# Two transformer-like blocks in one kernel: the finishing stage's first tiles of `x_in` and `o_in` loaded from within the delta stage

## The chip, the cores and the metric

The kernel runs on one core of one Trainium2 chip. The metric is the device time of one execution in microseconds (us), given as the median of several runs.

## The reference

The input is x of 8 x 1024 tokens with 128 features. It passes two blocks. What bears on this case is the second one:

```
xn = _layernorm(x)
x  = x + L1_attn(xn) + L1_ffn(xn)

# L1_attn, a delta rule: a state S goes through the sequence in chunks
mid   = U - W @ S.T
O     = Q @ S.T + (Q @ K.T * M) @ mid
S_new = S + mid.T @ K
o = o * rsqrt(mean(o * o, -1) + EPS) * rms_w
o = o.reshape(B, L, P) @ Wo

# L1_ffn, with a blockwise FP4 rounding of every operand
xq = fp4_quant_dequant(x);  h = silu(xq @ wg.T) * (xq @ wu.T)
out = fp4_quant_dequant(h) @ fp4_quant_dequant(w_down).T
```

The first block (an attention over 512 parameter tokens and a mixture of 16 experts) is untouched here.

## The kernel before

The kernel is a row of passes, each in a block of its own: setup, turn, tokens, experts, project, delta, finish. In a block each engine has its own written order of instructions, and engines wait for each other through semaphores. At the end of a block all five engines meet at a barrier, and none starts on the next block before all have come. SBUF buffers and semaphores that a pass opens for itself are closed at its end. Those that `two_blocks_kernel` opens stay until the end.

The project pass writes to DRAM, among other things, `xq_scratch`: the FP4-rounded and transposed input of the feed-forward part, [128, 8192]. It is complete before the delta pass begins.

The delta pass works through GROUPS = 8 groups of 128 tokens of each of the 8 sequences, and each group in CG = 4 chunks of 32. A chunk is a chain between the engines: TensorE forms `dl_s` (L1787), VectorE the residue `rT` and `r` (L1922, L1924), TensorE `dl_m` (L1798), ScalarE `mid` (L1846), TensorE `dl_s` again (L1807), VectorE the state `S` and `ST` (L1934, L1937), and ScalarE copies the outputs to `o_buf` (L1850). Between them VectorE solves the triangular systems of the next groups (L1888, L1895). TensorE fills its waits with products on `idle_in` (L1766). At the end of group g ScalarE issues the store of `o_buf` to `o_scratch` (L1855), which counts up `o_stored[g % 2]`. SyncE issues the loads of the groups: `load_v(g + 1)` (L1721) waits until group g - 1 has used its `v_in`, and `load_k(g + 3)` (L1707, L1711, L1715) follows it while there is such a group. After the last `load_v(7)` SyncE waits for all stores of `o_buf`, and the block ends.

The finish pass works through TILES = 16 tiles of 512 tokens. All engines run the same sweep: in step s a stage with lag n works on tile s - n. SyncE (lag 0) loads, for each tile, `o_in` (the attention rows, L2045) and then `x_in` (the feed-forward input, L2047) into two buffers each. TensorE multiplies `x_in` with the gate and up weights in `up_proj` (L2066). There are four subtiles, and for each a product `fin_g` and a product `fin_u`. Every product of float32 numbers runs as two passes, and shows as two MATMUL records. ScalarE takes them out through Silu and Copy as `gated` and `lifted` (L2103, L2105). VectorE (lag 1) first turns `o_in` (L2145), then multiplies `gated` with `lifted` in `join` (L2174), and does all the rest of the normalising and FP4 rounding in order. TensorE (lag 2) then does the last products (`fin_h` L2075, `fin_f` L2085 to L2090). One tile of `o_in` has four groups: tile 0 reads groups 0 to 3 of `o_scratch`, tile 1 groups 4 to 7.

Of the kernel before, what the change touches and what calls it, by code (L numbers as in the profile page):

```python
# [28 lines left out]
P = 128  # L29
BATCH, SEQ, DIM = 8, 1024, 128  # L30
TOKENS = BATCH * SEQ
TILE = 512
# [16 lines left out]
GROUPS = SEQ // GROUP  # L49
# [19 lines left out]
def wait_free(eng, sem, t, per_tile, depth=2):  # L69

    if isinstance(t, int) and t < depth:
        return
    eng.wait_ge(sem, (t - (depth - 1)) * per_tile)
# [21 lines left out]
def sweep(eng, tiles, stages, straight_steps=0):  # L95

    most = max(lag for lag, _ in stages)
    first = max(most + 2 + (most % 2), straight_steps)

    def straight(s):
        for lag, stage in stages:
            if 0 <= s - lag < tiles:
                stage(s - lag, (s - lag) % 2)

    for s in range(first):
        straight(s)
    with eng.Fori(first // 2, tiles // 2) as i:
        for u in range(2):
            for lag, stage in stages:  # L110
                stage(2 * i + (u - lag), (u - lag) % 2)
    for s in range(tiles, tiles + most):
        straight(s)
# [59 lines left out]
def tile_of(ap, t, u):  # L173

    half = slice(GROUPS // 2 * u, GROUPS // 2 * u + GROUPS // 2)
    return ap[half, :, bass.ds(t // 2 * GROUP, GROUP)].rearrange("g p t -> p g t")

def by_group(ap):

    return ap.rearrange("p (g t) -> p g t", t=GROUP)
# [7 lines left out]
def two_blocks_kernel(nc, x, key, value, norm_scale, wg, bg, w1, b1, w2, b2,  # L189
                      Wq, Wk, Wv, Wb, conv_q, conv_k, conv_v, rms_w, Wo, w_gate, w_up, w_down, out):  # L190
    with ExitStack() as ctx:
# [3 lines left out]
        def scratch(name, shape, dt=F32):  # L195
            return nc.dram_tensor(name, shape, dt, kind="Internal").ap()
# [4 lines left out]
            x_loaded=[ctx.enter_context(nc.semaphore(f"x_loaded{b}")) for b in range(BATCH)],  # L201
# [23 lines left out]
        kept = dict(  # L225
            kq=scratch("kq_scratch", [GROUPS, P, 2, BATCH * GROUP]),
            k=scratch("k_scratch", [GROUPS, P, BATCH * GROUP]),
            kr=scratch("k_rows_scratch", [GROUPS, P, BATCH * GROUP]),
            v=scratch("v_scratch", [GROUPS, P, BATCH * GROUP]),
            xq=scratch("xq_scratch", [P, TOKENS]),  # L230
            o=scratch("o_scratch", [GROUPS, P, BATCH * GROUP]),
            gate=scratch("gate_scratch", [EXPERTS, TOKENS]),
        )
# [16 lines left out]
        with ExitStack() as front:  # L250
            f = dict(
                xmT=front.enter_context(nc.sbuf_tensor("xmT", [P, TOKENS], F32)),
                gate=kept["gate"],
            )
# [19 lines left out]
            experts_pass(nc, w, f)  # L274
        early.close()
        project_pass(nc, w, kept)
        delta_pass(nc, w, kept)
        finish_pass(nc, w, kept, out)

# [1355 lines left out]
def delta_pass(nc, w, kept):  # L1636

    with ExitStack() as ctx:
# [3 lines left out]
        def sem(name):  # L1642
            return ctx.enter_context(nc.semaphore(name))
# [32 lines left out]
        s_added, st_ready, o_copied, o_stored = sem("s_added"), sem("st_ready"), sem("o_copied"), [sem(f"o_stored{i}") for i in range(2)]  # L1676
# [22 lines left out]
        def _(block):  # L1699
            @block.sync  # L1700
            def _(sp):
                whole = "p n t -> p (n t)"

                def load_k(g):
                    if g >= 2:
                        sp.wait_ge(grammed, QUARTERS * (g - 1))
                    sp.dma_start(k_in[g % 2][:, :, :].rearrange(whole), kept["k"][g, :, :])\  # L1707
                      .then_inc(k_loaded[g % 2], 16)
                    if g >= 4:
                        sp.wait_ge(read_s, STEPS * (g - 3))  # L1710
                    sp.dma_start(kq_in[g % 4][:, :, :, :].rearrange("p a n t -> p a (n t)"), kept["kq"][g, :, :, :])\  # L1711
                      .then_inc(k_loaded[g % 2], 16)
                    if g >= 4:
                        sp.wait_ge(out_done, STEPS * (g - 3))
                    sp.dma_start(ak[g % 4][:, 1, :, :].rearrange(whole), kept["kr"][g, :, :])\  # L1715
                      .then_inc(k_loaded[g % 2], 16)

                def load_v(g):
                    if g >= 2:
                        sp.wait_ge(rt_ready, STEPS * (g - 1))  # L1720
                    sp.dma_start(v_in[g % 2][:, :, :].rearrange(whole), kept["v"][g, :, :])\  # L1721
                      .then_inc(v_loaded[g % 2], 16)

                load_k(0)
                load_k(1)
                load_v(0)
                load_k(2)
                for g in range(GROUPS):
                    if g + 1 < GROUPS:
                        load_v(g + 1)  # L1730
                    if g + 3 < GROUPS:
                        load_k(g + 3)
                for u in range(2):
                    sp.wait_ge(o_stored[u], 16 * GROUPS // 2)

# [245 lines left out]
def finish_pass(nc, w, kept, out):  # L1981

    with ExitStack() as ctx:
        def sb(name, shape, dt=F32):
            return ctx.enter_context(nc.sbuf_tensor(name, shape, dt))

        def sem(name):
            return ctx.enter_context(nc.semaphore(name))

        def ps(name, shape):  # L1990
            return ctx.enter_context(nc.psum_tensor(name, shape, F32))

        NT = TILE // CH
        NB = FFN // FP4
        o_in = [sb(f"o_in{i}", [P, TILE]) for i in range(2)]
        x_in = [sb(f"x_in{i}", [P, TILE]) for i in range(2)]
        rows, sq = sb("o_rows", [P, TILE]), sb("o_sq", [P, TILE])
        m2, inv = sb("o_m2", [P, NT]), sb("o_inv", [P, NT])
        oN = [sb(f"oN{i}", [P, TILE]) for i in range(2)]
# [8 lines left out]
        ps_u = [[ps(f"fin_{a}{i}", [P, 512]) for i in range(2)] for a in "gu"]  # L2008
        ps_h = [ps(f"fin_h{c}", [P, TILE]) for c in range(3)]
        ps_f = ps("fin_f", [P, SUBS, DIM])  # L2010
        o_loaded = [sem(f"o_loaded{i}") for i in range(2)]
        x_loaded = [sem(f"x_in_loaded{i}") for i in range(2)]
        turned, squared, inverted = sem("o_turned"), sem("o_squared"), sem("o_inverted")
        o_chain, o_ready, up, silued, joined = sem("o_chain"), sem("o_ready"), sem("ffn_up"), sem("silued"), sem("joined")
        gate_up, up_copied = sem("ffn_gate_up"), sem("up_copied")
# [13 lines left out]
        def _(block):  # L2029
            @block.gpsimd  # L2030
            def _(pool):
                pool.memset(minus_c[:, :], -FP4_SHIFT * FP4_ONE).then_inc(c_set, 1)

                def invert_o(t, u):
                    pool.wait_ge(o_chain, 3 * t + 2)
                    pool.tensor_tensor(inv[:, :], m2[:, :], w["minus_half"][:, 0:1].to_broadcast([P, NT]), ALU.pow).then_inc(inverted, 1)  # L2036

                sweep(pool, TILES, [(1, invert_o)])

            @block.sync  # L2040
            def _(sp):
                def load(t, u):
                    cols = bass.ds(TILE * t, TILE)
                    wait_free(sp, turned, t, 1)
                    sp.dma_start(by_group(o_in[u][:, :]), tile_of(kept["o"], t, u)).then_inc(o_loaded[u], 16)  # L2045
                    wait_free(sp, up, t, SUBS)
                    sp.dma_start(x_in[u][:, :], kept["xq"][:, cols]).then_inc(x_loaded[u], 16)  # L2047

                def store(t, u):
                    sp.wait_ge(final, t + 1)  # L2050
                    sp.dma_start(out.rearrange("b s d -> (b s) d").rearrange("(j p) d -> p j d", p=P)
                                 [:, bass.ds(SUBS * t, SUBS), :], result[u][:, :, :]).then_inc(stored[u], 16)

                sweep(sp, TILES, [(0, load), (2, store)])
                for u in range(2):
                    sp.wait_ge(stored[u], 16 * TILES // 2)
# [204 lines left out]
```

## Time and profile before

| | us |
|---|---|
| median of 3 runs | 1580.95 (1580.23 to 1583.77) |
| the profiled execution, its time | 1580.85 |
| its span, first to last instruction | 1579.1 |
| what lies around the span | 1.75 |
| boundary between the delta and the finish pass | 1337.0 |

The profile gives the busy time of TensorE's matmuls as 1327.4 us (84% of the span), of VectorE as 1272.6 us (81%), of ScalarE as 872.4 us (55%) and of GpSimd as 143.9 us (9%). In the rows, PE is TensorE's matmul, PEld its weight load, DVE is VectorE, ACT ScalarE, POOL GpSimd, and SPq or ACTq is the instruction that issues a DMA on SyncE or ScalarE. `[0.49 <-PE dl_s L1807]` behind a row says that its engine had been idle for 0.49 us, and that it was this instruction that ended the wait. `issue` is time in which the engine waited for nothing that the profile shows.
### The profile page before, as it was taken

How to read it: one execution, taken by the hardware profiler on the slowest of the kernel's cores; microseconds unless marked ns; L12 is line 12 of the kernel's file. 1: busy time of each engine (PE TensorE's matmuls, PEld its weight loads, DVE VectorE, ACT ScalarE, POOL GpSimd, SP SyncE). 2: the span in 40 equal slices, each digit the busy share in tenths (PEclk: the TensorE clock that was granted, in tenths of full speed). 3: DMA queues.
4: the chain of work that ended last, by engine and by line, in shares of the span. 5: the costliest groups of instructions: out<-in, count | busy, mean ns of one | idle time of the engine just before them, and what ended most of it. 6: DMA issues, size and time to landing. Idle time of an engine off the chain costs nothing. (4 is left out here: it accounts for less than half of the span.)

```text
span 1579.1 us, 37302 instructions
## 1 busy us (share of the span) xinstructions
PE 1327.4 (84%) x13511; PEld 982.0 (62%) x13511; DVE 1272.6 (81%) x2826; ACT 872.4 (55%) x1583; POOL 143.9 (9%) x94
## 2 busy tenths in 40 slices
PE   2689979999999999999979999327776776788887
PEld 1566656777777777777747777325454444566666
DVE  4777539989988989889878888387777883899996
ACT  1575338777777777777757777202112211667664
POOL 2410000000000000000022222200000000211221
PEclk9899999999999999999989999669889989899998
DMA  8000013433333333333313554622222001111110
GB/s 241 1 1 1 7 37 122 121 119 114 116 117 116 120 118 117 117 117 120 116 41 110 157 153 140 232 89 84 83 84 84 31 31 58 33 61 60 60 59 22
DMA packets 122266, 142.31 MB, mean 90 GB/s; under 512 B 8768, under 2 KB 78752, under 8 KB 121120
## 3 DMA queue, kind: packets, MB, share of 16 engines
q1 hardware_dynamic: 117712, 134.52, 27.5%
q10 hardware_dynamic: 4432, 6.08, 1.1%
q8 instruction: 87, 1.43, 0.4%
q14 instruction: 35, 0.29, 0.1%
HBM read 106.49 MB, written 34.08 MB: 89 GB/s over the span
## 5 line engine op out<-in xcount | busy, mean ns | idle before, releaser
L1184 ACT ACTIVATE glu_a<-moe_a,b1s 128x512 f32<-128x512 f32 x256 | 176.5, 689 | 142.8 <-PE moe_a L1085 135.5
L1189 ACT ACTIVATE b_raw<-moe_b,b1s 128x512 f32<-128x512 f32 x256 | 176.4, 689 | 0.7 <-PE moe_b L1085 0.6
L1237 DVE TENSOR_TENSOR glu_a<-glu_a,gate_row 128x512 f32<-128x512 f32 x256 | 175.2, 684 | 0.0
L1229 DVE SCALAR_TENSOR_TENSOR glu_a<-glu_a,b_raw 128x512 f32<-128x512 f32 x256 | 175.1, 684 | 0.1
L1083 PE MATMUL moe_a<-x_hi,w_hi 128*128 128x512 f32 x256 | 148.3, 579 | 4.7 <-DVE w_lo L1246 4.7
L1220 DVE TENSOR_SCALAR b_raw<-b_raw 128x512 f32<-128x512 f32 x256 | 108.6, 424 | 50.3 <-ACT b_raw L1189 47.2
L1103 PE MATMUL moe_y<-glu_a,w2s 128*128 128x512 f32 x256 | 131.6, 594 | 1.5 <-DVE glu_a L1237 1.3
L1085 PE MATMUL moe_b<-x_hi,w_lo 128*128 128x512 f32 x256 | 101.2, 395 | 0.0
L1085 PE MATMUL moe_a<-x_hi,w_lo 128*128 128x512 f32 x256 | 101.0, 394 | 0.0
L1084 PE MATMUL moe_a<-x_lo,w_hi 128*128 128x512 f32 x256 | 100.5, 393 | 0.0
L1084 PE MATMUL moe_b<-x_lo,w_hi 128*128 128x512 f32 x256 | 100.4, 392 | 0.0
L1083 PE MATMUL moe_b<-x_hi,w_hi 128*128 128x512 f32 x256 | 100.1, 391 | 0.0
L1260 DVE TENSOR_TENSOR a_lo<-glu_a,a_hi 128x512 fp32r<-128x512 f32 x128 | 87.5, 684 | 0.1
L1161 ACT ACTIVATE a_hi<-glu_a 128x512 fp32r<-128x512 f32 x128 | 80.0, 625 | 4.0 <-DVE glu_a L1237 3.9
L1895 DVE TENSOR_TENSOR tinv<-tinv,solve_prod 128x252 f32<-128x252 f32 (+15 forms) x248 | 77.7, 338 | 3.2
L1582 PE MATMUL prj<-nT_hi,conv_hi 128*128 128x512 f32 x192 | 78.1, 407 | 1.6 <-DVE nT_lo L1480 1.6
L1083 PEld LDWEIGHTS moe_a<-x_hi,w_hi 128*128 128x128 f32 x256 | 48.3, 189 | 48.2 <-ACT glu_a L1184 23.9
L1584 PE MATMUL prj<-nT_hi,conv_lo 128*128 128x512 f32 x192 | 76.2, 397 | 0.0
L1583 PE MATMUL prj<-nT_lo,conv_hi 128*128 128x512 f32 x192 | 76.2, 397 | 0.0
L1888 DVE TENSOR_TENSOR solve_prod<-lower,tinv 128x252 f32<-128x252 f32 (+15 forms) x248 | 74.6, 326 | 1.7
L1759 PE MATMUL dl_g<-kq_in,k_in 32*32 32x64 f32 x2048 | 45.1, 246 | 34.7 <-DMA ak<-k_rows_scratch 22.2
L1766 PE MATMUL dl_idle<-idle_in 128*128 128x512 bf16 x224 | 72.5, 420 | 1.8 <-issue 1.8
(281 smaller groups left out, 3060.5 us busy)
## 6 DMA issues: line engine op xcount, KB each, us to landing
gate_row<-gate_scratch SPq DMA_DIRECT2D x256, 256.0 KB, 3.1
kq_in<-kq_scratch SPq DMA_DIRECT2D x8, 1024.0 KB, 7.2
acc<-in_L_attn_inputs SPq DMA_DIRECT2D x8, 512.0 KB, 10.5
kq_scratch<-q_out SPq DMA_DIRECT2D x16, 256.0 KB, 2.9
xq_scratch<-qT SPq DMA_DIRECT2D x16, 256.0 KB, 2.0
v_scratch<-v_out SPq DMA_DIRECT2D x16, 256.0 KB, 2.3
k_scratch<-k_out SPq DMA_DIRECT2D x16, 256.0 KB, 2.8
k_rows_scratch<-k_rows SPq DMA_DIRECT2D x16, 256.0 KB, 3.2
```

The source lines that it names most:

```text
L1083: pe.matmul(bank[:, :], w1_hi[:, e, s, :], hi, start=True, stop=False)
L1084: pe.matmul(bank[:, :], w1_hi[:, e, s, :], lo, start=False, stop=False)
L1085: return pe.matmul(bank[:, :], w1_lo[:, e, s, :], hi, start=False, stop=True)
L1103: pe.matmul(bank, w["w2"][:, e, :], glu_a[e % 4][:, :], start=(e == 0), stop=False, skip_group_check=True).then_inc(down, 1)
L1161: act.activation(a_hi[i % 2][:, :], glu_a[e % 4][:, :], ACT.Copy).then_inc(a_hi_ready, 1)
L1184: act.activation(glu_a[e % 4][:, :], ps_a[u][:, :], ACT.Gelu_apprx_sigmoid, bias=w["b1"][:, 0, e:e + 1]).then_inc(a_glu, 1)
L1189: act.activation(b_raw[u][:, :], ps_b[u][:, :], ACT.Identity, bias=w["b1"][:, 1, e:e + 1])\
L1220: dve.tensor_scalar(b_raw[u][:, :], b_raw[u][:, :], 1.0 + LIMIT, 1.0 - LIMIT, ALU.min, ALU.max).then_inc(b_cut, 1)
L1229: dve.scalar_tensor_tensor(a, a, GLU_LIMIT, b_raw[u][:, :], ALU.min, ALU.mult)\
L1237: dve.tensor_tensor(a, a, gate_row[e % 4][:, :], ALU.mult).then_inc(weighted, 1)
L1260: dve.tensor_tensor(a_lo[i % 2][:, :], glu_a[e % 4][:, :], a_hi[i % 2][:, :], ALU.subtract)\
L1582: pe.matmul(bank[:, :], hi, nT_hi[u][:, j:j + TILE], start=start, stop=False)
```

## The change

The buffers `o_in` and `x_in` and their semaphores are opened in `two_blocks_kernel`, ahead of the delta pass, and both passes hold them. In the delta pass SyncE issues, after `load_v(7)`, the loads of `x_in` for tiles 0 and 1, waits until two stores on each `o_stored` have landed (those of groups 0 to 3), and issues the load of `o_in` for tile 0. The finish pass leaves these three loads out.

```
+        kept.update(
+            o_in=[keep(f"o_in{i}", [P, TILE]) for i in range(2)],
+            x_in=[keep(f"x_in{i}", [P, TILE]) for i in range(2)],
+            o_loaded=[ctx.enter_context(nc.semaphore(f"o_loaded{i}")) for i in range(2)],
+            x_in_loaded=[ctx.enter_context(nc.semaphore(f"x_in_loaded{i}")) for i in range(2)],
+        )
         delta_pass(nc, w, kept)
...
                     if g + 3 < GROUPS:
                         load_k(g + 3)
+                for t in range(2):
+                    sp.dma_start(kept["x_in"][t][:, :], kept["xq"][:, TILE * t:TILE * t + TILE])\
+                      .then_inc(kept["x_in_loaded"][t], 16)
+                for u in range(2):
+                    sp.wait_ge(o_stored[u], 16 * GROUPS // 4)
+                sp.dma_start(by_group(kept["o_in"][0][:, :]), tile_of(kept["o"], 0, 0)).then_inc(kept["o_loaded"][0], 16)
                 for u in range(2):
                     sp.wait_ge(o_stored[u], 16 * GROUPS // 2)
...
                 def load(t, u):
                     cols = bass.ds(TILE * t, TILE)
+                    if isinstance(t, int) and t == 0:
+                        return
                     wait_free(sp, turned, t, 1)
                     sp.dma_start(by_group(o_in[u][:, :]), tile_of(kept["o"], t, u)).then_inc(o_loaded[u], 16)
+                    if isinstance(t, int) and t == 1:
+                        return
                     wait_free(sp, up, t, SUBS)
                     sp.dma_start(x_in[u][:, :], kept["xq"][:, cols]).then_inc(x_loaded[u], 16)
```

SyncE's queue over the end of the delta pass and the start of the finish pass, in the kernel before (`v_in` are the delta pass's last two loads, and the two branches mark the barrier):

```order
L1721 DMA v_in0<-v_scratch 128x1024
L1721 DMA v_in1<-v_scratch 128x1024
L450 UNCONDITIONAL_BRANCH
L2040 UNCONDITIONAL_BRANCH
L2045 DMA o_in0<-o_scratch 128x4x128
L2047 DMA x_in0<-xq_scratch 128x512
L2045 DMA o_in1<-o_scratch 128x4x128
L2047 DMA x_in1<-xq_scratch 128x512
```

The same place on SyncE after the change:

```order
L1728 DMA v_in0<-v_scratch 128x1024
L1728 DMA v_in1<-v_scratch 128x1024
L1741 DMA x_in0<-xq_scratch 128x512
L1741 DMA x_in1<-xq_scratch 128x512
L1745 DMA o_in0<-o_scratch 128x4x128
L457 UNCONDITIONAL_BRANCH
L2051 UNCONDITIONAL_BRANCH
L2058 DMA o_in1<-o_scratch 128x4x128
```

Three loads of 256 KB each stand ahead of the barrier now, right behind the last `v_in`, and the first load behind the barrier is that of tile 1's `o_in`. On the other four engines no instruction changes its place.

## Rows read from the trace of the kernel before

**Rows 1.** The chain that ended last, in order of time: start, length, what
```profile
1337.43 3.17 DMA x_in<-xq_scratch
...
1342.18 1.17 PE fin_u L2066 x2
...
1344.51 0.59 PE fin_u L2066 x2
```

**Rows 2.** The timeline at the boundary: start, length, engine, line, what; in brackets idle time before
```profile
1333.58 0.34 ACTq L1855 DMA_DIRECT2D o_scratch<-o_buf  x1
1337.00 0.10 POOL L2032 MEMSET minus_c<- 128x1 f32 x1 [328.24 <-POOLq L450]
...
1339.92 0.71 DVE L2145 STREAM_TRANSPOSE o_rows<-o_in 128x512 f32<-128x512 f32 x1 [6.34 <-DMA o_in<-o_scratch]
...
1340.64 1.54 PE L2066 MATMUL fin_g<-wgu,x_in 128*128 128x352 f32 x2 [6.98 <-DMA x_in<-xq_scratch]
...
1347.51 0.46 ACT L2105 ACTIVATE lifted<-fin_u 128x352 f32<-128x352 f32 x1
...
1348.07 1.63 DVE L2174 TENSOR_TENSOR hid_f<-gated,lifted 128x1408 f32<-128x1408 f32 x1 [7.44 <-ACT lifted L2105]
```

**Rows 3.** All waits of VectorE after the boundary: total us, times, longest
```profile
DVE hid_f L2174 <- ACT lifted L2105: 7.4, 1, 7.4
DVE o_rows L2145 <- DMA o_in<-o_scratch: 6.3, 1, 6.3
DVE o_rows L2162 <- POOL o_inv L2036: 4.3, 16, 0.3
```

**Rows 4.** Stretches round the boundary: length, busy us by engine, PEclk, DMA share, GB/s
```profile
1333.50:1337.00 3.50, 0.16 (x1) 0.00 (x0) 0.08 (x1) 0.05 (x1) 0.00 (x1) 1.00 0.38 152
1337.00:1337.50 0.50, 0.00 (x0) 0.00 (x0) 0.00 (x0) 0.00 (x0) 0.10 (x1) 1.00 0.00 0
1337.50:1340.60 3.10, 0.00 (x0) 0.00 (x0) 0.68 (x1) 0.00 (x0) 0.00 (x0) 0.51 0.72 231
1340.60:1344.30 3.70, 3.66 (x6) 2.18 (x7) 0.04 (x1) 0.93 (x2) 0.00 (x0) 0.50 0.49 161
```

**Rows 5.** The timeline at an earlier boundary, where the inputs were ready
```profile
138.24 1.52 PE L921 MATMUL tok_w<-xsT,keyT 128*128 128x512 f32 x3 [1.55 <-PEq L450]
```

**Rows 6.** The timeline where the last delta load is issued
```profile
1274.63 0.33 SPq L1721 DMA_DIRECT2D v_in<-v_scratch  x1
...
1276.74 0.21 PE L1798 MATMUL dl_m<-r,tt 32*32 32x32 f32 x1 [1.20 <-issue]
...
1278.99 0.29 DVE L1934 TENSOR_TENSOR S<-S,dl_s 128x128 f32<-128x128 f32 x1 [0.49 <-PE dl_s L1807]
```

**Rows 7.** DMA queues in 1275.5:1277.8, then in 1277.8:1279.3: packets, MB, busy share
```profile
q1 hardware_dynamic: 144, 0.52, 71.9%
...
q8 instruction: 1, 0.02, 5.3%
```

**Rows 8.** The same in 1239.7:1241.4, then in 1241.4:1243
```profile
q1 hardware_dynamic: 127, 0.52, 91.1%
...
q8 instruction: 1, 0.02, 3.6%
```

**Rows 9.** The timeline of TensorE and VectorE across that transfer
```profile
1243.85 0.60 PE L1807 MATMUL dl_s<-ak,mid 32*32 32x64 f32 x26 [2.87 <-issue]
...
1244.49 0.29 DVE L1934 TENSOR_TENSOR S<-S,dl_s 128x128 f32<-128x128 f32 x1 [0.44 <-PE dl_s L1807]
```

**Rows 10.** DMA queue of SyncE's and other loads in 1338.0:1343.7
```profile
q1 hardware_dynamic: 1872, 1.31, 71.4%
```

**Rows 11.** The delta stage between the v_in issues, columns as in rows 4
```profile
1200.70:1238.80 38.10, 26.83 (x1055) 18.15 (x1056) 29.27 (x100) 7.78 (x21) 0.00 (x0) 0.91 0.23 86
1238.80:1274.60 35.80, 25.75 (x1056) 17.46 (x1057) 29.49 (x101) 7.65 (x21) 0.00 (x0) 0.95 0.10 34
```

**Rows 12.** The last stretches, columns as in rows 4
```profile
1569.00:1572.00 3.00, 2.60 (x12) 2.63 (x13) 0.00 (x0) 0.30 (x1) 0.00 (x0) 0.50 0.00 0
```

More of the change, by code:

```diff
@@ L1994, in finish_pass @@
         NB = FFN // FP4
-        o_in = [sb(f"o_in{i}", [P, TILE]) for i in range(2)]
-        x_in = [sb(f"x_in{i}", [P, TILE]) for i in range(2)]
+        o_in, x_in = kept["o_in"], kept["x_in"]
         rows, sq = sb("o_rows", [P, TILE]), sb("o_sq", [P, TILE])
@@ L2010, in finish_pass @@
         ps_f = ps("fin_f", [P, SUBS, DIM])
-        o_loaded = [sem(f"o_loaded{i}") for i in range(2)]
-        x_loaded = [sem(f"x_in_loaded{i}") for i in range(2)]
+        o_loaded, x_loaded = kept["o_loaded"], kept["x_in_loaded"]
         turned, squared, inverted = sem("o_turned"), sem("o_squared"), sem("o_inverted")
```

## The prediction

> **What bounds the kernel now.** I read the chain that ended last first. Around the boundary of the delta and the finish pass it runs through one load: SyncE issues tile 0's `x_in` at 1337.43, it takes 3.17 us, and TensorE's `fin_g` follows it at once [rows 1]. The timeline shows the same hole from all sides. The last store of `o_buf` is issued at 1333.58, the barrier opens at 1337.0 (the POOL row), TensorE then waits for `x_in` until 1340.64, and VectorE waits for `o_in` until 1339.92 [rows 2]. The reader should see that two waits lie behind each other here: from 1333.9 to 1337.0 for the store of `o_buf`, and from 1337.0 to 1340.64 for loads that only begin once the barrier has opened.
>
> The next view is the list of all waits of VectorE from the boundary to the end. It has three rows [rows 3]: 7.4 us for `lifted` of tile 0, 6.3 us for `o_in` of tile 0, and 16 short ones for GpSimd's `o_inv`, which itself waits for VectorE. So from the first `join` at 1348.07 on [rows 2] VectorE sets the pace of the whole stage and waits for no load and no product. Whatever brings that `join` forward brings the end forward by the same amount. The `join` follows the last `lifted` at 1347.51, and that follows TensorE's eighth product of tile 0.
>
> TensorE's clock is the third thing to look at. TensorE does next to nothing from 1333.5 to 1340.6, and the granted clock is 1.00 until 1337.5, then 0.51 on average, and 0.50 while TensorE works from 1340.6 to 1344.3 [rows 4]. In the chain the product at 1342.18 takes 1.17 us, the one at 1344.51 takes 0.59 us [rows 1]: the two levels of the clock, 1.2 and 2.4 GHz.
>
> **The change, part by part.** *Tile 0's `x_in` is there at the barrier.* TensorE can begin at 1337.0 instead of 1340.64. At the boundary before the token pass, where TensorE's inputs were ready, the start of TensorE at 138.24 is put down to the barrier alone, after 1.55 us of idle time [rows 5]. I see no sign of a start-up of its own. Gain: 1340.64 - 1337.0 = 3.64 us.
>
> *The clock in tile 0.* From the start of `fin_g` to the start of the last `lifted` it took 1347.51 - 1340.64 = 6.87 us, of which 3.7 us were at half clock [rows 2, 4]. After the change TensorE starts 0.5 us before the moment at which the clock fell, and I take that the clock falls there all the same (TensorE is busy for 0.16 of the 3.5 us before) and comes back after as long a stretch of work as before, 3.7 us from the start. Then the first 3.7 us hold 0.5 / 0.59 + 3.2 / 1.17 = 3.6 products; before they held 3.7 / 1.17 = 3.2. The 0.4 products more save 0.4 x 0.59 = 0.25 us afterwards. Gain so far: 3.9 us.
>
> *`o_in` of tile 0 and `x_in` of tile 1.* VectorE turns `o_in` at 1337.0 instead of 1339.92, but the `join` behind it waits for `lifted` in any case, so this is worth nothing by itself. `x_in` of tile 1 was in time before, and is not waited for. Tile 1's `o_in` is now the first load behind the barrier. It has from 1337 until VectorE's second turn, some 20 us. No cost. The load of `o_in` for tile 2 waits for the first turn, and that of `x_in` for tile 2 for the end of tile 0's products. Both move forward with what they wait for.
>
> *Three loads in the delta pass.* SyncE issues them right behind the last `v_in` at 1274.63 [rows 6]. The two waits for `o_stored` need only the stores of groups 0 to 3, and group 4 itself is over at about 1238.8, where the next `v_in` is issued [rows 11], so they hold up nothing. SyncE has nothing else to do until the final stores. What they can disturb is the transfer of others. `v_in` moves 0.52 MB from about 1275.6 to 1277.6 [rows 7]. Five of the loads in question (1.31 MB) took 71.4% of 5.7 us, or 4.1 us of all DMA engines [rows 10], so three take at least 3/5 of it, 2.4 us, and with gaps up to about 4 us. The queue is then busy until 1280 to 1281.6.
>
> TensorE fetches its own instructions through DMA. After `v_in` a fetch of 16 KB on q8 shows in 1277.8:1279.3, and none during the transfer [rows 7]. The same holds one group earlier: none in 1239.7:1241.4, one in 1241.4:1243 [rows 8]. There TensorE stood still for 2.87 us of `issue`, against 1.20 us at the later place [rows 6, 9]. So a fetch that falls on a transfer can be late by as much as the transfer lasts. VectorE has triangular work to fill such a gap: of the 2.87 us it lost 0.44 us [rows 9], and 0.49 us beside the 1.20 us [rows 6].
>
> The new loads may delay the fetch of 1277.9 by 2.4 us or more. TensorE then has the instructions of the fetch before, which it is just beginning to use at 1276.74, at half clock. Lower bound: nothing. Upper bound: a group with 2.1 MB more of loads behind its `v_in` takes 38.1 us against 35.8 us, with the same work [rows 11], which is 2.3 us. The added 0.79 MB would be 0.9 us of it in proportion. I take 0.3 us, near the lower end, because VectorE lost under 0.5 us at both places where I can see a single stall.
>
> The Trainium skill, DMA: Bandwidth & Descriptors, Queues, rings and completion order, says that each DMA engine goes round-robin between its queues packet by packet. By this rule the fetch would not wait for the whole burst, and this term would be nothing. The trace of this case speaks against it in the two places above, where the fetch came after the last data packet.
>
> *The tail.* From the last VectorE work on, TensorE's last products run partly at half clock (0.50 in 1569:1572) [rows 12]. This part moves with the rest. If the clock comes back at another point of it than now, this changes up to 1.9 us either way, which is what half clock for 3.7 us costs in tile 0. I take 0.
>
> Sum: -3.64 - 0.25 + 0.3 = -3.6 us. Against the profiled execution's own time of 1580.85 us this gives 1577.25 us, and the median before was 1580.95, 0.1 us away. I say 1577.3 us.
>
> **The rivals.** *A, as above*, 1577.3 us, with about 0.7 us either way from the clock and the fetch.
>
> *B, the clock does not fall.* TensorE's pause is now 3.4 us instead of 7 us. If the clock stays at 1.00, the eight products take 8 x 0.59 = 4.7 us and some 0.4 us for the start, 5.1 us instead of 6.87 us. The gain is 3.64 + 1.8 - 0.3 = 5.1 us, and the time 1575.7 us. Against it stands that the clock fell at 1276 with TensorE still partly busy.
>
> The Trainium skill, TensorE: Matmul & The Clock Gate, Part 1, ties the loss of the full clock to a long enough idle spell of TensorE. By this rule B is possible, since the pause is about halved. The trace only shows that 7 us were enough.
>
> *C, the clock comes back later.* If it stays at half for all eight products, they take 8 x 1.17 = 9.4 us less the 0.5 us at full clock, about 9 us, or 2.1 us more than now. The gain is 3.64 - 2.1 - 0.3 = 1.2 us, and the time 1579.6 us. With a part of it, 1579.
>
> *D, the fetch is late and VectorE loses the upper bound*, 2.3 us. The gain is 3.9 - 2.3 = 1.6 us, and the time 1579.3 us.
>
> *E, the change doesn't do what it says:* TensorE has no instructions at hand behind the barrier, which the wait for `x_in` covers now. A fetch and the start after it cost 1.2 to 2.9 us of `issue` where they show [rows 6, 9]. With 2.4 us the gain is 1.2 us, and the time 1579.6 us. The earlier boundary [rows 5] speaks against it.
>
> The Trainium skill, Runtime: NRT & Kernel Launch, Instruction fetch mechanics, says that a taken branch to a page that is not at hand forces a fetch before execution goes on. This would be E. The earlier boundary does not show it.
>
> *F, slower.* The late fetch stalls TensorE at 1279 to 1283, while its clock is at half, and the clock then stays at half through group 6. TensorE is busy for 25.75 us of such a group, nearly all of it at full clock [rows 11], and a product takes twice as long at half clock [rows 1]. If a third of the 25.75 us more lay on the chain between the engines, that would be some 8.5 us. The time is 1580.85 - 3.9 + 8.5 = 1585.4 us. It decides from 3.9 + 3.2 = 7.1 us of loss on. VectorE's own work covers most of that group, so I give it little.
>
> **How the numbers follow.** A measurement of this kernel can tell about 0.2%, 3.2 us, from no change: faster means below 1577.8 us, slower above 1584.1 us. Chances: A 0.57, B 0.12, C 0.12, D 0.10, E 0.05, F 0.04. A's own spread crosses 1577.8, and I put 0.49 of its 0.57 below it. Faster: 0.49 + 0.12 = 0.61. Slower: F, of which a part would end between, 0.03. Same: 0.36. The range goes from B with a good tail, 1575.2, to D and E, 1579.8. It leaves out F, the worst of C and the ends of the tail.
>
> **What would show it.** Right: TensorE's first `fin_g` within 0.2 us of the barrier, no wait for DMA there, the first `join` 3.6 to 4 us earlier against the start of the span, three rows of VectorE's waits with `lifted` at about 3.9 us less and `o_in` gone. The clock's low stretch should begin within tile 0 (B: none, C: all of it). D and F show as `issue` of TensorE in 1277 to 1284 above 1.2 us, a fetch on q8 after 1280, and a boundary later than 1337.0. E shows as `issue` in front of `fin_g`. The forecast is wrong if the first `join` comes earlier and the end does not: then something other than VectorE paces the stage.

## The result

| | before | after |
|---|---|---|
| median of 20 runs each | 1583.52 us (1577.0 to 1589.65) | 1580.34 us (1574.28 to 1585.43) |
| profiled execution, its span | 1579.1 us | 1573.5 us |
| from the last `v_in` issue to the barrier | 62.4 us | 61.0 us |
| from the barrier to the first `join` | 11.1 us | 7.8 us |
| from the first `join` to the end | 231.0 us | 231.2 us |

The ratio is 0.9975, with a 95% interval of 0.9963 to 0.9987. That is 4.0 us faster (2.1 to 5.9 us); the two medians alone are 3.2 us apart. The kernel before now has a median of 1583.52 us over 20 runs, where the first three gave 1580.95. So the change is what can be compared, and the absolute times are some 2.6 us higher than those that the prediction started from. The measured 1580.34 us itself lies 0.5 us above the top of the forecast's range of 1575.2 to 1579.8 us.

The chain of the changed kernel has no DMA in it at the boundary (start, length, what). TensorE stands where [rows 1] had the load:

```profile
1334.60 1.51 PE fin_g L2081 x2
1336.11 1.17 PE fin_u L2081 x2
...
1338.45 0.89 PE fin_u L2081 x2
1339.34 0.59 PE fin_g L2081 x2
...
1341.75 0.47 ACT lifted L2120
```

The timeline of the changed kernel at the boundary, in the order of [rows 2] (start, length, engine, line, what, and in brackets the idle time before):

```profile
1331.13 0.34 ACTq L1868 DMA_DIRECT2D o_scratch<-o_buf  x1
1334.55 1.16 SPq L2058 DMA_DIRECT2D o_in<-o_scratch  x2
1334.55 0.10 POOL L2043 MEMSET minus_c<- 128x1 f32 x1 [324.71 <-POOLq L457]
...
1334.59 0.71 DVE L2160 STREAM_TRANSPOSE o_rows<-o_in 128x512 f32<-128x512 f32 x1 [3.45 <-PEq L457]
1334.60 1.51 PE L2081 MATMUL fin_g<-wgu,x_in 128*128 128x352 f32 x2 [3.37 <-PEq L457]
...
1341.75 0.46 ACT L2120 ACTIVATE lifted<-fin_u 128x352 f32<-128x352 f32 x1
...
1342.31 1.63 DVE L2189 TENSOR_TENSOR hid_f<-gated,lifted 128x1408 f32<-128x1408 f32 x1 [7.01 <-ACT lifted L2120]
```

VectorE and TensorE start 0.04 to 0.05 us after GpSimd's first instruction, and what ended their wait is the barrier (`PEq L457`). The store of `o_buf` still takes the same 3.42 us from its issue to the barrier (1331.13 to 1334.55, before 1333.58 to 1337.00).

All waits of VectorE from the barrier to the end, which answer to [rows 3]:

```profile
DVE hid_f L2189 <- ACT lifted L2120: 7.0, 1, 7.0
DVE o_rows L2177 <- POOL o_inv L2047: 4.3, 16, 0.3
DVE o_rows L2160 <- PEq L457: 3.5, 1, 3.5
```

The wait for `o_in` of 6.3 us is gone. In its place is the 3.5 us that the barrier takes. Both waits in front of the `join` together went from 13.7 to 10.5 us. No wait for a load or a product follows the first `join`, so all of the gain before it arrives at the end.

The stretches round the boundary, with columns as in [rows 4]:

```profile
1331.20:1334.50 3.30, 0.02 (x1) 0.00 (x0) 0.00 (x0) 0.00 (x0) 0.00 (x0) 0.64 0.41 161
1334.50:1338.40 3.90, 3.81 (x7) 2.34 (x8) 0.71 (x1) 0.93 (x2) 0.10 (x1) 0.50 0.46 134
1338.40:1342.00 3.60, 3.60 (x13) 2.29 (x12) 0.00 (x0) 2.57 (x6) 0.00 (x0) 0.93 0.00 0
```

PEclk is 0.64 on average already ahead of the barrier. In this execution the clock fell while TensorE paused for the store. So tile 0 begins at half clock.

### The profile page after: what moved, and what is told of

It is laid out like the page before. It is cut to its first block and busy times, and to the rows that moved or that the text cites. A ratio compares the mean times of both kernels' runs of the same rounds, so it can differ in the third digit from the quotient of the medians.

```text
span 1573.5 us, 37303 instructions
## 1 busy us (share of the span) xinstructions
PE 1334.2 (85%) x13511; PEld 984.6 (63%) x13511; DVE 1273.3 (81%) x2826; ACT 871.9 (55%) x1583; POOL 143.8 (9%) x94
## 5 line engine op out<-in xcount | busy, mean ns | idle before, releaser
L491 POOL TENSOR_TENSOR rs<-stats_var,minus_half 128x60 f32<-128x60 f32 (+1 forms) x2 | 11.0, 5502 | 667.7 <-DVE stats_var L483 667.7
```

## The experiments

Each run has one profile and, where a ratio is given, 6 to 20 timed runs against 20 to 35 of the kernel before on the same chip. The times of single executions spread over more than 10 us. Profiles of these kernels show where most of it comes from: the last `v_in` is issued anywhere between 1269 and 1282 us, ahead of everything that the change touches. So the stretches inside a profile tell more here than the total. The first five columns are from the profiles, in us. "Loads twice" and "loads four times" issue the three early loads once or three times in the delta pass and again in the finish pass.

| kernel | last `v_in` issue | `v_in` to barrier | last store issue to barrier | barrier to `fin_g` | barrier to first `join` | ratio to before |
|---|---|---|---|---|---|---|
| before | 1274.6 | 62.4 | 3.4 | 3.6 | 11.1 | |
| before, again | 1281.0 | 62.2 | 3.4 | 3.6 | 11.7 | |
| changed | 1273.5 | 61.0 | 3.4 | 0.05 | 7.8 | 0.9975 |
| changed, again | 1280.1 | 62.0 | 3.4 | 0.04 | 7.8 | 0.9979 |
| `x_in` alone | 1275.5 | 61.3 | 3.4 | 0.04 | 7.7 | 0.9971 |
| `o_in` alone | 1279.8 | 62.4 | 3.4 | 2.8 | 10.8 | 0.9998 |
| loads twice | 1274.9 | 61.0 | 3.4 | 3.7 | 12.2 | 0.9999 |
| loads four times | 1269.3 | 61.3 | 3.4 | 3.8 | 11.3 | 1.0009 |
| changed, 16 idle products | 1275.0 | 61.3 | 3.8 | 0.04 | 5.6 | 0.9959 |
| before, 32 idle products | 1272.8 | 64.3 | 7.3 | 3.7 | 11.0 | 1.003 |
| changed, wait moved | 1274.3 | 58.8 | 1.0 | 0.04 | 5.6 | 0.9960 |
| before, wait moved | 1282.4 | 60.3 | 1.0 | 4.1 | 11.4 | 0.9990 |
| changed, wait moved, 12 idle products | 1274.1 | 57.2 | 1.0 | 0.04 | 5.6 | 0.9941 |

### Both kernels again

> The changed kernel once more, as it is. My theory: the gain sits between the barrier and the first join (11.07 us before, 7.76 us in the first profile), and the rest of the 5.6 us between the two profiles is the place of the clock's low stretches. It expects the stretch from the barrier to the first join at 7.2 to 8.6 us again, the stretch from the last v_in issue to the barrier anywhere in 60 to 64 us, and a gain over the kernel before of 3 to 4.5 us. The rival, that the delta pass itself got faster by 1.4 us, expects 61.0 us there within 0.3.

Measured: 1578.43 us against 1582.41 us, a ratio of 0.9979 (0.9965 to 0.9993). The first `join` came 7.83 us after the barrier. The stretch from the last `v_in` to the barrier was 61.95 us, not 61.0. So the 1.4 us by which the first profile was shorter there did not come back in full, and the last `v_in` came later this time and not 1.1 us earlier. A small gain in the delta pass is not excluded all the same. From the last `v_in` issue to the last store's issue it takes 57.0 to 59.3 us in the five profiles without an early `x_in` and 56.2 to 58.5 us in the eight with one. Four of the five show 58.8 us or more, and the fifth, 57.0 us, has the delta pass of the kernel before up to that store. The ranges overlap, and the run with the loads and no gain from them, further down, shows no shorter time (0.9999, 0.9983 to 1.0016).

> The kernel before once more, for a second profile of it. In three profiles of kernels with early loads the clock had already fallen at the barrier, and the stretch from fin_g to the last lifted took 7.1 to 7.2 us; in the first profile of the kernel before it took 6.9, in the run that loads everything twice 7.9. Expected here: 11.0 to 12.2 us from the barrier to the first join, of which 3.6 to 3.7 is the wait for x_in, and 61 to 63 us from the last v_in issue to the barrier. A value under 10.5 would mean that half of the gain is the place of the clock's low stretch.

Measured: 62.2 us from the last `v_in` to the barrier, and 11.71 us from there to the first `join`, 3.63 us of it for `x_in`. The two profiles of the kernel before average 11.4 us and the two of the changed kernel 7.8 us. The difference of 3.6 us is the length of the wait for `x_in`, and it agrees with the ratios (4.0 and 3.3 us).

### One load without the other

```
-                for u in range(2):
-                    sp.wait_ge(o_stored[u], 16 * GROUPS // 4)
-                sp.dma_start(by_group(kept["o_in"][0][:, :]), tile_of(kept["o"], 0, 0)).then_inc(kept["o_loaded"][0], 16)
...
-                    if isinstance(t, int) and t == 0:
-                        return
...
-                    if isinstance(t, int) and t == 1:
+                    if isinstance(t, int) and t < 2:
```

> Only the two x_in loads are early; o_in of tile 0 is loaded behind the barrier as before. My theory: x_in alone carries the gain. VectorE's first turn comes some 2.9 us after the barrier, the first join 7.2 to 8.6 us after it, and the gain is that of the whole change within noise. The rival, that both are needed, expects the join at 10 us or more after the barrier.

Measured: a ratio of 0.9971 (0.9955 to 0.9987). Its timeline at the boundary:

```profile
1336.73 0.10 POOL L2040 MEMSET minus_c<- 128x1 f32 x1 [326.16 <-POOLq L457]
...
1336.77 1.51 PE L2076 MATMUL fin_g<-wgu,x_in 128*128 128x352 f32 x2 [3.37 <-PEq L457]
...
1339.71 0.71 DVE L2155 STREAM_TRANSPOSE o_rows<-o_in 128x512 f32<-128x512 f32 x1 [6.39 <-DMA o_in<-o_scratch]
```

VectorE turns `o_in` 2.98 us after the barrier, and the first `join` comes 7.7 us after it all the same.

The other half, with only `o_in` of tile 0 early, and only this load left out behind the barrier:

```
-                for t in range(2):
-                    sp.dma_start(kept["x_in"][t][:, :], kept["xq"][:, TILE * t:TILE * t + TILE])\
-                      .then_inc(kept["x_in_loaded"][t], 16)
```

> Only the load of tile 0's o_in is early; both x_in loads are behind the barrier, now ahead of tile 1's o_in. VectorE turns o_in right behind the barrier. TensorE still waits for x_in, 3.1 to 3.3 us, since the load is now issued 0.43 us earlier and with nothing ahead of it. So my theory gives a gain of 0.3 to 0.6 us, which the times can't tell from none, and the first join 10.5 to 11.8 us after the barrier. The rival, that o_in matters too, expects the join under 10 us.

Measured: a ratio of 0.9998 (0.9984 to 1.0011). `fin_g` follows 2.77 us after the barrier, 0.9 us sooner than in the kernel before and not 0.3 to 0.5 us. The load of `x_in` is issued 0.43 us earlier, and then lands in some 0.5 us less; it no longer has an `o_in` ahead of it on the queue, to which I put this down without a run of its own. The gain of 0.9 us is below what the times can tell. Both runs together: `x_in` carries the change, and the early `o_in` of tile 0 is worth nothing beside it that the runs can tell.

### What the early loads cost

The three loads are issued in the delta pass, SyncE waits for them, and the finish pass loads everything again.

```
+                sp.wait_ge(kept["spare_loaded"], 48 * 1)
...
-                    if isinstance(t, int) and t == 0:
-                        return
...
-                    if isinstance(t, int) and t == 1:
-                        return
```

> The three loads in the delta pass alone: they are issued at the same place, SyncE waits for their landing before the block ends, and the finish pass loads everything again as before. So it has the cost of the early loads and none of their gain. My theory: they cost 0 to 0.9 us, the time is that of the kernel before within noise, the first join is 11 us after the barrier. The rival D expects 2.3 us more than before.

Measured: 1581.55 us against 1582.27 us, a ratio of 0.9999 (0.9983 to 1.0016). The first `join` comes 12.2 us after the barrier. It took 7.9 us from `fin_g` to the last `lifted`, since the clock stayed at half through most of tile 0's products. That is rival C's case in part. In the ten profiles where TensorE paused for some 3.4 us or more, this stretch ranges from 6.7 to 7.9 us. One set of loads alone leaves room for a cost of up to 2.5 us.

> As the run before, with the three loads issued three times, one set after the other has landed, 2.4 MB in all, nine loads, and again nothing gained by them. If a transfer delays TensorE's fetches in proportion to its bytes, this costs three times what the single set costs: by my 0.3 us 1 us, by rival D 7 us. With TensorE's fetches on q8 not held up by data of another queue it costs nothing.

Measured: a ratio of 1.0009 (0.9997 to 1.0022), 1.4 us more, with an interval from -0.5 to 3.5 us for all three sets. Where the transfers ran, TensorE stood still like this (SyncE's issues and TensorE's rows):

```profile
1269.71 1.19 SPq L1743 DMA_DIRECT2D x_in<-xq_scratch  x2
...
1271.00 0.38 SPq L1747 DMA_DIRECT2D o_in<-o_scratch  x1
...
1271.45 0.18 PE L1824 MATMUL dl_m<-r,tt 32*32 32x32 f32 x1 [1.20 <-issue]
...
1276.69 0.83 SPq L1750 DMA_DIRECT2D x_in<-xq_scratch  x2
...
1276.80 0.34 PE L1813 MATMUL dl_s<-kq_in,ST 32*32 32x64 f32 x8 [1.02 <-issue]
...
1281.93 0.42 PE L1833 MATMUL dl_s<-ak,mid 32*32 32x64 f32 x14 [0.80 <-issue]
```

Here `issue` takes 1.20, 1.02 and 0.80 us (the 1.20 us are there without the loads too [rows 6]), and from the last `v_in` to the barrier 61.3 us pass, no more than without the loads. The same place in the changed kernel:

```profile
1273.91 1.07 SPq L1741 DMA_DIRECT2D x_in<-xq_scratch  x2
...
1275.09 0.38 SPq L1745 DMA_DIRECT2D o_in<-o_scratch  x1
...
1275.65 0.18 PE L1811 MATMUL dl_m<-r,tt 32*32 32x32 f32 x1 [1.20 <-issue]
...
1281.02 0.31 PE L1800 MATMUL dl_s<-kq_in,ST 32*32 32x64 f32 x8 [1.02 <-issue]
```

The DMA queues of the changed kernel in 1274.4:1278.5, and then in 1278.5:1280.1 (packets, MB, share of 16 engines):

```profile
q1 hardware_dynamic: 826, 1.25, 96.4%
```

```profile
q1 hardware_dynamic: 134, 0.06, 14.6%
q8 instruction: 1, 0.02, 3.7%
```

The fetch on q8 comes in the last part of the burst, with q1 still moving. It begins at 1278.60 and lands at 1279.55, and TensorE's wait of 1.02 us ends at 1281.02, 1.47 us behind the landing. The waits of 1.20 us at 1275.65 and, in the kernel before, of 2.87 us at 1243.85 [rows 9] end 1.51 and 1.48 us behind the landing of a fetch. This supports reading `issue` here as waiting for instructions. The first profile of the kernel before has no such wait at the later place. It is 0.5 to 1.0 us long in six of the eight profiles with an early `x_in`, and absent in the other two and in all five without. VectorE has work there in the changed kernel and does not wait. So the late fetch is real, and it costs nothing that the runs can tell. Three sets at 2.3 us each would be 6.9 us, which lies outside the interval, and D falls.

### The clock in tile 0

```
                 for g in range(GROUPS):
                     scan(g)
+                stay_awake(16)
```

> The changed kernel with 16 more idle products of TensorE at the end of the delta pass, some 3.4 us at full clock, which fill its pause before the barrier. My theory: half clock in tile 0 costs 1.4 to 1.9 us. The clock then stays at 1.00 through tile 0, the first join comes 5.6 to 6.2 us after the barrier instead of 7.76, and the time is about 1.7 us below that of the changed kernel. The rival, that the clock there does not matter since ScalarE sets the pace (0.59 us for each Silu or Copy), expects the join at 7.5 us or later.

Measured: 1575.25 us against 1582.41 us, a ratio of 0.9959 (0.9939 to 0.9978). The changed kernel of the same comparison had 1578.43. The stretches before and after the barrier at 1336.3:

```profile
1332.00:1336.30 4.30, 4.05 (x19) 1.67 (x17) 0.49 (x2) 0.28 (x1) 0.00 (x0) 1.00 0.31 124
1336.30:1342.00 5.70, 5.65 (x19) 3.72 (x20) 0.78 (x2) 3.88 (x9) 0.10 (x1) 1.00 0.32 95
```

PEclk is 1.00 in both. The first `join` follows the barrier after 5.6 us instead of 7.8. So half clock costs 2.2 us in tile 0, and ScalarE does not cap it at 7.5 us. The idle products overran the landing of the store by 0.4 us. Another 0.7 us is given back after the first `join` (below), so the profiles account for 1.1 us of gain over the changed kernel. By the medians it is 3.2 us, with single executions spread by 10 us. Rival B's figure of 5.1 us for the products is thus right (5.01 us here), but nothing in the change itself brings it about.

The same idea on the kernel before, with 32 products:

> The kernel before with 32 idle products of TensorE at the end of the delta pass, 6.8 us at full clock, which reach into the wait for x_in. Nothing else is changed. If half clock in tile 0 costs 1.7 us, then the first join comes 9.2 to 9.6 us after the barrier instead of 11.07 (as far as the idle products do not overrun 1340.6, which would cost up to 0.3 us), and the loads still cost the rest. If the clock does not matter it stays at 11.1.

Measured: 1586.29 us against 1582.27 us, a ratio of 1.003 (1.0018 to 1.0042), slower by 4.0 us by the medians (4.7 us by the ratio). The timeline at its boundary:

```profile
1329.05 7.73 PE L1766 MATMUL dl_idle<-idle_in 128*128 128x512 bf16 x35
...
1329.78 0.34 ACTq L1856 DMA_DIRECT2D o_scratch<-o_buf  x1
1337.03 0.10 POOL L2033 MEMSET minus_c<- 128x1 f32 x1 [327.01 <-POOLq L450]
...
1340.69 0.86 PE L2067 MATMUL fin_g<-wgu,x_in 128*128 128x352 f32 x2 [3.92 <-DMA x_in<-xq_scratch]
...
1341.98 1.24 PE L2067 MATMUL fin_g<-wgu,x_in 128*128 128x352 f32 x2
```

My expectation missed that TensorE comes to the barrier like every other engine. Its 32 idle products end at 1336.8, and the barrier opens at 1337.03, 7.25 us after the last store's issue instead of 3.4. The loads begin after it, so 3.8 us are lost. The clock was at 1.00 when TensorE began at 1340.69, after a pause of 3.9 us, and fell at 1342.

### The other wait of the boundary

```
-                for u in range(2):
-                    sp.wait_ge(o_stored[u], 16 * GROUPS // 2)
...
+                    if isinstance(t, int) and t == 1:
+                        for i in range(2):
+                            sp.wait_ge(kept["o_stored"][i], 16 * GROUPS // 2)
```

> The changed kernel with SyncE's wait for the last stores of o_buf moved behind the barrier, ahead of the load of tile 1's o_in; o_buf and its semaphores are kept open for it. My theory: the barrier now opens 3.4 us after the last copy to o_buf only because of that store. It expects the barrier some 2.4 us earlier against the last store's issue (0.9 us after it instead of 3.4), the clock still at 1.00 when tile 0 begins, the join 5.6 to 6.5 us after the barrier, and a time 3 to 4.5 us below the changed kernel. The rival, that another engine holds the barrier, expects less than 1 us.

Measured: 1574.34 us against 1582.41 us, a ratio of 0.9960 (0.9941 to 0.9979). The median is 4.1 us below that of the changed kernel in the same comparison, and by the two ratios it is 3.0 us; the intervals overlap. Its timeline at the boundary:

```profile
1332.14 0.34 ACTq L1868 DMA_DIRECT2D o_scratch<-o_buf  x1
1333.17 0.10 POOL L2043 MEMSET minus_c<- 128x1 f32 x1 [322.70 <-POOLq L459]
...
1333.21 0.83 PE L2084 MATMUL fin_g<-wgu,x_in 128*128 128x352 f32 x2 [0.98 <-PEq L459]
...
1338.79 1.63 DVE L2192 TENSOR_TENSOR hid_f<-gated,lifted 128x1408 f32<-128x1408 f32 x1 [4.86 <-ACT lifted L2123]
```

The barrier opens 1.03 us after the store's issue, TensorE pauses for only 0.98 us, and the first `join` comes 5.6 us after the barrier. That would be 2.4 + 2.2 = 4.6 us. Of this 0.7 us is given back later, nearly all of it one tile on, so the profiles give 3.9 us. Further on in the same timeline TensorE pauses for 9 us, and VectorE waits for ScalarE:

```profile
1351.95 2.82 PE L2093 MATMUL fin_h<-ident,hid_f 128*128 128x128 f32 x12 [9.04 <-DVE hid_f L2249]
...
1356.05 0.46 ACT L2121 ACTIVATE gated<-fin_g 128x352 f32<-128x352 f32 x1 [0.64 <-PE fin_g L2084]
...
1362.03 0.89 DVE L2232 SCALAR_TENSOR_TENSOR hid_f<-h_over,hid_f 128x704 f32<-128x704 f32 x1 [0.58 <-ACT h_over L2144]
```

The clock is low after that pause in all profiles, but against the first `join` it comes back some 1 us later here (18.2 us behind it, and 16.8 and 17.1 us in the first profiles of before and after). So tile 2's first `fin_g` and `fin_u` run at half clock. ScalarE takes them out in its written order ahead of `h_size` and `h_over` of tile 1, and VectorE waits for `h_over` for 0.58 us, and for 0.19 us once more four tiles on. In the first profiles of before and after this wait does not show at all [rows 3]. From the first `join` to the start of VectorE's last instruction it takes 217.8 us instead of 217.1.

The wait is not tied to this edit. It follows the moment at which the clock comes back, whatever the kernel:

| clock back, us behind the first `join` | 15.9 to 17.2 (seven profiles) | 17.4 (two) | 17.8 | 18.0 | 18.2 | 18.3 |
|---|---|---|---|---|---|---|
| VectorE's wait for `h_over` in tile 1, us | none | 0.17, 0.19 | 0.39 | 0.48 | 0.58 | 0.62 |

The two profiles at 17.4 are the kernel before, again, and `o_in` alone; then come loads twice, before with 32 idle products, wait moved, and changed with 16 idle products.

The moved wait without any early load:

> The kernel before with only the wait for the last stores moved behind the barrier (ahead of tile 1's o_in), and no early load. If the two waits of the boundary simply add up, the barrier opens 1.0 us after the last store's issue instead of 3.4, x_in still takes 3.6 us from there, TensorE pauses some 4.6 us instead of 7, and the gain is 2.4 us, with up to 2 us more where the shorter pause keeps the clock. With the store of o_buf still under way, x_in may land later, by up to 1.5 us; then the gain is 1 us.

Measured: 1584.18 us against 1585.76 us, a ratio of 0.9990 (0.9979 to 1.0001), 1.6 us (-0.2 to 3.3). The barrier opens 1.03 us after the store's issue, 2.4 us sooner. But `fin_g` follows 4.09 us after it, 0.45 us later than before, with the last store still under way (no run shows that this is why), and the clock fell within the 5 us pause of TensorE. By the profiles the two edits do more together (3.9 us on top of the early loads) than the moved wait does alone (2.4 us at the barrier, and the same 11.4 us from there to the `join`). The timed runs do not separate the two. Only with both edits does TensorE's pause come down to 1 us, after which the clock stayed at full level in both profiles.

### The tail

```
+                    if isinstance(t, int) and t == TILES - 1:
+                        pe.wait_ge(silued, SUBS * TILES)
+                        for _ in range(12):
+                            pe.matmul(ps_u[0][0][:, 0:P], w["ident"][:, :], w["ident"][:, :], start=True, stop=True)
                     pe.wait_ge(h_ready, 2 * (t + 1))
```

> The kernel with the moved wait, and 12 idle products of TensorE (2.6 us at full clock) in its pause ahead of the last tile's fin_h. My theory: the last products run at half clock for some 7 of 9.9 us after that pause, 2 to 3 us of it lost. It expects the stretch from VectorE's last instruction to the end at 10.2 to 11.5 us instead of 13.1, and a time 2 to 3 us below the moved kernel's. If the idle products do not hold the clock up, they take 5 us, overrun the pause, and cost 1 to 1.5 us.

Measured: 1572.91 us against 1582.27 us, a ratio of 0.9941 (0.9923 to 0.9960). The last stretches of the kernel with the moved wait alone, which answer to [rows 12]:

```profile
1559.50:1563.50 4.00, 3.27 (x16) 3.25 (x16) 0.00 (x0) 0.59 (x1) 0.00 (x0) 0.50 0.00 0
1563.50:1567.50 4.00, 3.83 (x27) 3.64 (x26) 0.00 (x0) 0.13 (x1) 0.00 (x0) 0.79 0.00 0
```

And with the idle products:

```profile
1555.20:1558.50 3.30, 1.63 (x13) 1.41 (x14) 0.79 (x1) 1.56 (x3) 0.00 (x0) 1.00 0.00 0
1558.50:1562.50 4.00, 4.00 (x37) 4.00 (x38) 0.00 (x0) 0.00 (x0) 0.00 (x0) 1.00 0.00 0
```

PEclk stays at 1.00, and the stretch from the start of VectorE's last instruction to the end takes 11.3 us instead of 14.0. The expectation counted from that instruction's end, which is 10.4 us here and 13.2 us with the moved wait alone. The 14.0 us stand in every other profile but one: with the moved wait and no early load it is 12.5 us, with no idle product at all. So the place of the clock's low stretch alone can make 1.6 us of the 2.8 us, and one profile does not show that the idle products made them. They did not fill TensorE's pause either:

```profile
1549.73 2.84 PE L2091 MATMUL fin_g<-ident 128*128 128x128 f32 x24
1556.04 1.53 PE L2097 MATMUL fin_h<-ident,hid_f 128*128 128x128 f32 x12 [3.46 <-DVE hid_f L2253]
```

The pause behind them is 3.46 us, and 3.80 us with the moved wait alone. There PEclk was 0.50 in 1545:1551.5, one tile ahead of the end, and here it was 1.00 in 1543:1549.7, before any idle product had run. An earlier low stretch of this kernel's clock, 0.50 in 1486:1492.8, is followed by two waits of VectorE for `h_over`:

```profile
1495.71 0.89 DVE L2236 SCALAR_TENSOR_TENSOR hid_f<-h_over,hid_f 128x704 f32<-128x704 f32 x1 [0.35 <-ACT h_over L2148]
1497.31 0.89 DVE L2236 SCALAR_TENSOR_TENSOR hid_f<-h_over,hid_f 128x704 f32<-128x704 f32 x1 [0.70 <-ACT h_over L2148]
```

From the first `join` to the end it takes 229.5 us against 231.8 us with the moved wait alone, 2.4 us less, and the two ratios give 3.0 us with overlapping intervals. This is the fastest kernel of the study, but what the idle products have to do with it stays open.

## Why the prediction was right

*The bound, and what follows the first `join`.* Right. The wait for `x_in` was on the path, VectorE sets the pace after it, and the 231.0 us from there to the end stayed at 231.2 us. The term of 3.64 us is the whole gain: 3.6 us by the profiles. One of its signs was misread. The wait for `lifted` was to shrink by about 3.9 us and shrank by 0.4, since VectorE turns `o_in` 2.9 us sooner and begins to wait sooner. With only `x_in` early the turn ends as late as before, and the `join` comes at the same place.

*No start-up behind the barrier.* Right, 0.05 us. Rival E falls with it, in every profile of an early `x_in`.

*The clock in tile 0.* The step failed. I took 0.5 us at full clock from 1337.0 and a saving of 0.25 us, so 6.6 us from `fin_g` to the last `lifted`. It took 7.15, 7.22 and 7.07 us in the three profiles. The clock had fallen before the barrier, during the pause for the store. The first profile before did not show this, as the clock fell at 1337.5 there. Against the two profiles before, 6.87 and 7.51 us, no saving shows. That the half clock is there even with the shorter pause, so that A and not B came, was right. B's pace of 5.0 us was right too, and was seen where TensorE was kept busy.

*The cost of the loads.* I took 0.3 us. The runs cannot tell it from zero: 0.9999 (0.9983 to 1.0016) for one set, and 1.0009 (0.9997 to 1.0022) for three. The interval for three sets ends at 3.5 us, or 1.2 us for each, so the upper bound of 2.3 us was too high. The proportion of 2.3 us for 2.1 MB behind a `v_in` would give 2.6 us for the 2.4 MB of the nine loads. That is inside the interval, but the profile does not show it: the last `v_in` to the last store took 57.9 us, against 59.0 and 58.8 us before. Why the groups with more loads are longer stays open. I also misread the second place of [rows 8]. The fetch began at 1241.46 there, with the last packets of `v_in` still starting up to 1241.67 (17 packets on q1 in 1241.4:1243), so only one of my two places had the fetch behind the whole transfer. If the cost is zero, the sum holds two errors, 0.25 us too much gain and 0.3 us too much cost, and that they cancel is luck.

*The size.* Forecast was -3.6 us, measured -4.0 us (-5.9 to -2.1). The forecast time of 1577.3 us stands on the first median of 1580.95 us. On the later one of 1583.52 us it would be 1579.9 us, against 1580.34 us measured. As an absolute time the measured one lies above the range of 1575.2 to 1579.8 us; as a difference it lies well inside. The range took no account of how far a median of three runs can lie from that of twenty.

*The tail.* It moved with the rest, 14.04 and 14.05 us. I had treated the clock there as chance, up to 1.9 us either way. The other profiles bear this out in part: 14.0 us in all but two, 12.5 us in one whose tail is unchanged, and 11.3 us in the one with idle products.

## What to carry to other kernels

Look at what follows a barrier: loads that need nothing of the last stage can be issued before it, and the gain is the wait of the one engine that the rest hangs on, here 3.6 us for `x_in` and nothing for `o_in`. Then ask what else TensorE's pause at that place costs: shortening it from 3.4 to 1 us gave, in the profiles, 2.4 us for the wait itself and 2.2 us for the clock, of which 0.7 us was lost again later. Where single executions spread by 10 us and an edit is worth 3, measure the stretch that it touches in more than one profile of each kernel before reading a total.

## What the runs showed of the hardware

TensorE's clock at the start of tile 0 depended on the pause before it, but not by one length. After pauses of 5.0 to 7.1 us it was at half clock in all six profiles, and after 3.4 us in all three. After a pause of 3.9 us that followed 7.7 us of dense idle products it was still at full clock, fell 1.4 us after TensorE had begun again, and was then low (0.52 in 1342:1345.5). After pauses of 0.3 and 1.0 us it stayed at full clock in all three profiles.

In the first profile of the changed kernel the fetch of TensorE's instructions began 4.1 us into the burst of 1.3 MB and 1.4 us before its last packet had landed: q8 and q1 both moved in 1278.5:1280.1. In all eight profiles with an early `x_in` it began in the last part of the burst, 0.1 to 1.5 us before the end. In the first profile before, it came behind the last data packet in one of the two places that I had looked at, and among the last packets in the other. The Trainium skill, DMA: Bandwidth & Descriptors, Queues, rings and completion order, has DMA engines go round-robin between queues by packets. This trace agrees in so far as the fetch did not wait for the last packet of the burst. Why it came 1.7 us after the point at which it came before (5.6 us behind the fetch ahead of it instead of 3.8) stays open.
